# A CIN and MLP tower on one core: X0 kept in DRAM by field, six units of 16 samples, and stores of two transfers placed anew

**Profiler page.** The page is one execution under the profiler, slowest core; times in us unless marked ns, Lnnn a source line. Parts: engine busy times, 40 slices in busy tenths (PEclk is TensorE's granted clock), DMA queues, the critical chain, the costliest instruction groups (busy, mean ns, idle before and its releaser), DMA issues.

```text
span 208.7 us, 4516 instructions
## 1 busy us (share of the span) xinstructions
PE 178.4 (85%) x1790; PEld 120.6 (58%) x1790; DVE 146.2 (70%) x107; ACT 79.9 (38%) x277; POOL 103.1 (49%) x100
## 2 busy tenths in 40 slices
PE   0094887697889898949799999999999998899995
PEld 0083866475465667527466666667667675556541
DVE  1003786669898979297979899899999978610213
ACT  3000338525435353520616445364554545620310
POOL 3777877787878778787877877700000000000000
PEclk9999699999999999999999999999999999999999
DMA  4374865857898676876869978995779300000000
GB/s 112 76 168 101 237 187 144 207 154 192 233 250 196 158 188 159 186 184 160 231 128 252 245 170 199 223 253 138 201 191 288 100 0 3 0 3 0 0 0 0
DMA packets 30631, 30.88 MB, mean 148 GB/s; under 512 B 16818, under 2 KB 24114, under 8 KB 30611
## 3 DMA queue, kind: packets, MB, share of 16 engines
q1 hardware_dynamic: 14674, 28.25, 48.1%
q10 hardware_dynamic: 12864, 1.55, 5.5%
q0 software_dynamic: 3072, 0.79, 5.1%
HBM read 29.01 MB, written 1.57 MB: 147 GB/s over the span
## 4 chain that ended last, share of the span: by engine, by line
PE 37%; POOL 37%; issue 11%; DMA 8%; DVE 3%; ACT 1%; SPq 1%; ACTq 0%; DVEq 0%
POOL emb L205 37%; PE x_ps L327 16%; PE x_ps L431 3%; PE ps L361 3%; DMA emb<-table,idx_sb 3%; PE ring L315 3%; PE x_ps L303 3%; PE x_ps L414 3%; DMA ax<-x_rows 2%; PE ring L368 2%; DVE z L233 2%; DMA x_rows<-emb 2%; PE ring L425 2%; PE ps L347 1%; ACT bd L491 1%
## 5 line engine op out<-in xcount | busy, mean ns | idle before, releaser
L205 POOL DMA_INDIRECT emb<-table,idx_sb x96 | 102.9, 1071 | 31.8 <-issue 28.9
L233 DVE TENSOR_TENSOR z<-ring,ax 128x2048 f32<-128x2048 f32 (+1 forms) x54 | 108.3, 2047 | 14.1 <-PE ring L315 14.0
L327 PE MATMUL x_ps<-z,w_sb 128*64 128x256 f32 (+1 forms) x864 | 95.4, 364 | 11.0 <-DVE z L233 7.2
L327 PEld LDWEIGHTS x_ps<-z,w_sb 128*64 128x64 f32 x864 | 60.2, 140 | 37.4 <-ACT x_sb L446 11.5
L219 DVE TENSOR_TENSOR z<-ax,rx 128x1536 f32<-128x1536 f32 (+1 forms) x18 | 28.4, 1576 | 21.7 <-DMA rx<-x_rows 12.1
L491 ACT ACTIVATE bd<-ps,mask_sb 128x96 f32<-128x96 f32 (+1 forms) x144 | 35.4, 438 | 0.3 <-PE ps L338 0.2
L446 ACT ACTIVATE x_sb<-x_ps 128x256 f32<-128x256 f32 (+1 forms) x36 | 13.1, 370 | 48.8 <-PE x_ps L303 37.9
L303 PE MATMUL x_ps<-z,w_sb 128*64 128x256 f32 (+1 forms) x216 | 24.1, 357 | 3.2 <-DVE z L219 3.2
L315 PE MATMUL ring<-x_sb,sel_sb 32*128 32x256 f32 (+1 forms) x288 | 18.9, 377 | 2.1 <-ACT x_sb L446 1.1
L303 PEld LDWEIGHTS x_ps<-z,w_sb 128*64 128x64 f32 x216 | 14.8, 137 | 9.8 <-DVE z L219 4.7
L446 ACT ACTIVATE x0i<-x0c 32x128 f32<-32x128 f32 (+1 forms) x54 | 16.4, 304 | 10.2 <-issue 9.8
(11 more groups left out here) (31 smaller groups left out, 44.1 us busy)
## 6 DMA issues: line engine op xcount, KB each, us to landing
ax<-x_rows SPq DMA_DIRECT2D x23, 384.0 KB
rx<-x_rows SPq DMA_DIRECT2D x23, 384.0 KB
rx<-x_rows SPq DMA_DIRECT2D x18, 192.0 KB
ax<-x_rows SPq DMA_DIRECT2D x18, 192.0 KB
emb<-table,idx_sb POOLq DMA_INDIRECT x96, 2.6
w_sb<-w SPq DMA_DIRECT2D x2, 384.0 KB, 5.0
x_rows<-emb ACTq DMA_DIRECT2D x14, 48.0 KB, 4.0
x0c<-x_rows SPq DMA_DIRECT2D x14, 48.0 KB
```

The source lines that it names most:

```text
L205: nc.gpsimd.indirect_dma_start(out=emb[:, g, :], out_offset=None, in_=table[:, :], in_offset=bass.IndirectOffsetOnAxis(ap=idx_sb[:, g:g + ...
L233: nc.vector.tensor_tensor(z2[:, u % 2, i, 0:J * n * D].rearrange("p (j s n) -> p j s n", j=J, s=2), right[:, :, :, 0:n // 2 * D], left, AL ...
L327: mm = nc.tensor.matmul(x2_ps[s * H:(s + 1) * H, 0:ns], w1_sb[:, i, j], z2[:, u % 2, i, at], start=(i == 0 and j == 0), stop=(i == I - 1 a ...
```

**Old kernel.**

| | us |
|---|---|
| time, median of 3 runs (lowest to highest) | 210.27 (209.67 to 211.22) |
| profiled execution: its time / its span | 210.52 / 208.7 |
| TensorE busy | 178.4 (85%) |
| VectorE busy | 146.2 (70%) |
| ScalarE busy (sorting `x0c` into `x0i`: 16.4) | 79.9 (38%) |
| GpSimd busy, 96 gathers, the last at about 133 us | 103.1 (49%) |
| TensorE busy from 80 to 90 / 90 to 100 / 100 to 110 us | 8.24 / 8.39 / 8.95 |
| TensorE busy from 130 to 140 / 140 to 150 us | 10.00 / 9.91 |
| VectorE idle before the layer 1 product, no engine as releaser | 8.6 in 7 waits, longest 3.7 |
| SyncE waiting for `x_rows<-emb` (stores) ahead of a load | 72.9 in 15 waits |
| store queue q10 | 12,864 packets, 1.55 MB |
| load queue q1 | 14,674 packets, 28.25 MB |

**Computes.**

```python
e = stack([tbl_f[ids[:, f]] for f in range(24)], axis=1)       # (512, 24, 16), gathered rows, X0
Xk, outs = e, []
for W in (W0, W1, W2):                                         # each to H = 64
    Wr = W.reshape(24, Xk.shape[1], 64)
    Xk = einsum("bfd,bhd,fho->bod", e, Xk, Wr)
    outs.append(Xk.sum(axis=2))
h = concatenate([concatenate(outs, axis=1), dense_ctx], axis=1)  # (512, 208)
h = maximum(h @ W_top1 + b_top1, 0)                            # 512 wide
h = maximum(h @ W_top2 + b_top2, 0)                            # 256 wide
y = h @ W_top3
```

**Modification.** The first 96 samples are now six units of 16, so there are 19 units instead of 18. `x0_rows` holds a unit by field: 24 rows of n samples x 16, and the rows of fields 0 to 7 once more behind them. A store is two DMAs (three blocks of fields, then the first block again), both on ScalarE's queue, with pieces of 128 bytes for a unit of 32; before it was three DMAs with pieces of 192, 128 and 64 bytes. A load of `rx` is three DMAs and one of `ax` three, with rows of 2,048 bytes for a unit of 32; before there were mostly two and two, with 3,072 bytes. The third load brings X0 straight into the layout `x0i` (96 partitions x 512 bytes for a unit of 32), so that ScalarE's sorting copies, and the zeroing of `x0i`, go; it has four buffers, freed by the turn on TensorE, where `x0c` had six. `z1` and `z2` read plain contiguous rows. The stores have new places in ScalarE's stream. The weights, ids and `w2` are laid out on the host to fit.

```diff
--- before.py
+++ after.py
@@ -7,25 +7,24 @@
 
 B, F, D = 512, 24, 16
 H = 64
-SMALL = 4
-SIZES = [16] * SMALL + [32] * 14
+SMALL = 6
+SIZES = [16] * SMALL + [32] * 13
 UNITS = len(SIZES)
 STARTS = [sum(SIZES[:u]) for u in range(UNITS)]
 LAST = UNITS - 1
 SWITCH = 7
 WARM = 10
 FIRST_STORES = 3
-START_STORES = {0: 3, 1: 4, 6: 9, 7: 10, 8: 11}
-MID_STORES = {4: 7, 5: 8, 8: 12, 9: 13, 10: 14, 11: 15, 12: 16, 13: 17}
-END_STORES = {2: 5, 3: 6}
-PIECES = [1] + [2] * 3 + [4] * 3 + [2] * 11
+EARLY_STORES = {0: 3, 1: 4, 3: 6, 4: 7, 7: 10, 8: 11, 9: 12}
+LATE_STORES = {1: 5, 5: 8, 6: 9, 9: 13, 10: 14, 11: 15, 12: 16, 13: 17, 14: 18}
 UB = max(SIZES)
 NS = UB // 2 * D
 NU = 2 * NS
 U, V, I, J = 8, 16, 3, 4
 ROW = UB * I * D
+BO = 16
 COLS = B * F // 128
-AXB, RXB, XCB = 4, 3, 6
+AXB, RXB, X0B = 4, 3, 4
 GB = 8
 FH = F // 2
 GC = (FH + 1) * GB
@@ -43,9 +42,9 @@
 
         return I * u + i + 1
 
-    def landed(u, buffers):
-
-        return 16 * sum(PIECES[w] for w in range(u % buffers, u + 1, buffers))
+    def landed(u, buffers, transfers):
+
+        return 16 * transfers * (u // buffers + 1)
 
     with ExitStack() as ctx:
         def sb(name, shape, dt=f32):
@@ -77,8 +76,7 @@
-        x0c = sb("x0c", [U * 4, XCB, GB, I, D])
-        x0i = sb("x0i", [I * 32, GB, D])
+        x0i = sb("x0i", [F * UB // GB, X0B, GB * D])

@@ -123,59 +120,53 @@
         block = ctx.enter_context(nc.Block())
 
         def rows_of(u):
-            m = SIZES[u] * I * D
-            return x0_rows[u][0:V * m].rearrange("(v m) -> v m", m=m)
-
-        def store(eng, u, parts=(0, 1)):
+
+            m = SIZES[u] * D
+            return x0_rows[u][0:(F + U) * m].rearrange("(f m) -> f m", m=m)
+
+        def store(eng, u):
 
             n = SIZES[u]
-            eng.wait_ge(gathered[u], 16 * I * n // 16)
+            nb = n // BO
+            eng.wait_ge(gathered[u], 16 * I * nb)
             first = STARTS[u] * F // 128
-            src = emb[:, first:first + I * n // 16].rearrange("p (h i) d -> p h (i d)", i=I)
-            dst = rows_of(u).rearrange("(c h a) (b n) -> c (a b) h n", c=2, h=n // 16, b=n)
-            if 0 in parts:
-                eng.dma_start(dst[0], src).then_inc(stored[u], 16)
-            if 1 in parts:
-                eng.dma_start(dst[1][:, :, 0:2 * D], src[:, :, D:3 * D]).then_inc(stored_again[u], 16)
-                eng.dma_start(dst[1][:, :, 2 * D:3 * D], src[:, :, 0:D]).then_inc(stored_again[u], 16)
+            src = emb[:, first:first + I * nb].rearrange("p (i b) d -> p i (b d)", i=I)
+            dst = x0_rows[u][0:(F + U) * n * D].rearrange("(i p x) -> p i x", i=I + 1, x=nb * D)
+            eng.dma_start(dst[:, 0:I], src).then_inc(stored[u], 16)
+            eng.dma_start(dst[:, I], src[:, 0]).then_inc(stored[u], 16)
 
         @block.sync
         def _(sp):
             def load(u):
 
-                m = SIZES[u] * I * D
+
+                m = SIZES[u] * D
                 rows = rows_of(u)
-                piece = m // PIECES[u]
-                parts = [slice(k * piece, (k + 1) * piece) for k in range(PIECES[u])]
-
-                def by_v():
-                    sp.wait_ge(stored[u], 16)
-                    sp.wait_ge(stored_again[u], 32)
-                    if u >= RXB:
-                        sp.wait_ge(z1_done, u - RXB + 1)
-                    for at in parts:
-                        src = rows[:, at].rearrange("v (a n) -> v a n", a=1).to_broadcast([V, U, piece])
-                        sp.dma_start(rx[:, u % RXB, at], src).then_inc(rx_in[u % RXB], 16)
-
-                def by_u():
-                    sp.wait_ge(stored[u], 16)
-                    if u >= AXB:
-                        sp.wait_ge(z2_done, products(u - AXB, I - 1))
-                    for at in parts:
-                        src = rows[0:U, at].rearrange("(a u) n -> a u n", a=1).to_broadcast([V, U, piece])
-                        sp.dma_start(ax[:, u % AXB, at], src).then_inc(ax_in[u % AXB], 16)
-
-                if u == 0:
-                    by_u()
-                    by_v()
-                else:
-                    by_v()
-                    by_u()
-                if u >= XCB:
-                    sp.wait_ge(x0_sorted, u - XCB + 1)
-                q = SIZES[u] // GB
-                sp.dma_start(x0c[0:q * U, u % XCB].rearrange("p b i d -> p (b i d)"),
-                             rows[0:U].rearrange("u (q n) -> q u n", q=q)).then_inc(x0c_in[u % XCB], 16)
+
+                def by_v(i):
+                    src = rows[i * U:i * U + V].rearrange("v (a n) -> v a n", a=1)
+                    sp.dma_start(rx[:, u % RXB, i * m:(i + 1) * m],
+                                 src.to_broadcast([V, U, m])).then_inc(rx_in[u % RXB], 16)
+
+                def by_u(i):
+                    src = rows[i * U:(i + 1) * U].rearrange("(a u) n -> a u n", a=1)
+                    sp.dma_start(ax[:, u % AXB, i * m:(i + 1) * m],
+                                 src.to_broadcast([V, U, m])).then_inc(ax_in[u % AXB], 16)
+
+                sp.wait_ge(stored[u], 32)
+                if u >= RXB:
+                    sp.wait_ge(z1_done, u - RXB + 1)
+                for i in range(I):
+                    by_v(i)
+                if u >= AXB:
+                    sp.wait_ge(z2_done, products(u - AXB, I - 1))
+                for i in range(I):
+                    by_u(i)
+                if u >= X0B:
+                    sp.wait_ge(x0_turned, u - X0B + 1)
+                k = F * SIZES[u] // GB
+                sp.dma_start(x0i[0:k, u % X0B], rows[0:F].rearrange("f (q n) -> (f q) n", n=GB * D))\
+                    .then_inc(x0i_in[u % X0B], 16)
 
             sp.dma_start(ids_sb[:], ids).then_inc(ids_in, 16)
             sp.dma_start(w0a_sb[:], w0a).then_inc(w0_in, 16)
@@ -184,7 +175,6 @@
             sp.dma_start(sel_sb[:], sel).then_inc(consts_in, 16)
             sp.dma_start(eye_sb[:], eye).then_inc(consts_in, 16)
             sp.dma_start(w1_sb[:], w1).then_inc(w1_in, 16)
-            store(sp, 0, parts=(1,))
             for u in range(UNITS):
                 load(u)
             for dst, src in ((w2_sb, w2), (wt1a_sb, wt1[0:128]), (wt1b_sb, wt1[128:2 * H + H + D]),
@@ -212,13 +202,13 @@
             def layer1(u):
                 n = SIZES[u]
                 m = n * I * D
-                dve.wait_ge(rx_in[u % RXB], landed(u, RXB))
-                dve.wait_ge(ax_in[u % AXB], landed(u, AXB))
+                dve.wait_ge(rx_in[u % RXB], landed(u, RXB, I))
+                dve.wait_ge(ax_in[u % AXB], landed(u, AXB, I))
                 if u >= 2:
                     dve.wait_ge(l1_done, u - 1)
-                nc.vector.tensor_tensor(z1[:, u % 2, :, 0:n * D].rearrange("p i (b d) -> p i b d", d=D),
-                                        ax[:, u % AXB, 0:m].rearrange("p (b i d) -> p i b d", i=I, d=D),
-                                        rx[:, u % RXB, 0:m].rearrange("p (b i d) -> p i b d", i=I, d=D),
+                nc.vector.tensor_tensor(z1[:, u % 2, :, 0:n * D],
+                                        ax[:, u % AXB, 0:m].rearrange("p (i x) -> p i x", i=I),
+                                        rx[:, u % RXB, 0:m].rearrange("p (i x) -> p i x", i=I),
                                         ALU.mult).then_inc(z1_done, 1)
 
             def layer2(u, i):
@@ -330,14 +320,14 @@
                     mm.then_inc(l2_done, 1)
 
             def x0_by_column(u):
-                pe.wait_ge(x0_sorted, u + 1)
+                k = F * SIZES[u] // GB
+                pe.wait_ge(x0i_in[u % X0B], landed(u, X0B, 1))
                 if u >= 1:
                     pe.wait_ge(bd_done, u)
                 if u >= 2:
                     pe.wait_ge(g_copied, u - 1)
-                mm = nc.tensor.transpose(ps7[:, 4 * GC:4 * GC + I * 32], x0i[:].rearrange("p b d -> p (b d)"),
-                                         eye_sb[0:I * 32, 0:I * 32])
-                mm.then_inc(x0_turned, 1)
+                nc.tensor.transpose(ps7[:, 4 * GC:4 * GC + k], x0i[0:k, u % X0B], eye_sb[0:k, 0:k])\
+                    .then_inc(x0_turned, 1)
 
             def x2_by_column(u):
                 pe.wait_ge(x2_copied, u + 1)
...
@@ -348,9 +338,9 @@
                                              x2_sb[:, g * 128:(g + 1) * 128], eye_sb[:])
                 tp.then_inc(x2_turned, 1)
 
-            def outer_sums(u, built):
+            def outer_sums(u):
                 groups = SIZES[u] // 16
-                pe.wait_ge(bd_done, built)
+                pe.wait_ge(bd_done, min(u + 2, UNITS))
                 pe.wait_ge(x2t_copied, u + 1)
                 if u >= 1:
                     pe.wait_ge(g_copied, u)
...
@@ -467,28 +457,15 @@
                 m = SIZES[u] // 16 * 128
                 copy(x2t[:].rearrange("p g c -> p (g c)")[:, 0:m], ps6[:, 0:m]).then_inc(x2t_copied, 1)
 
-            def x0_sort(u):
-                q = SIZES[u] // GB
-                act.wait_ge(x0c_in[u % XCB], 16 * (u // XCB + 1))
-                if u == 0:
```

(65 more changed lines are left out.)

**After the run.** The kernel now needs 0.57% less time.

| | us |
|---|---|
| before, median of 15 runs (lowest to highest) | 209.39 (207.16 to 211.22) |
| changed, median of 15 runs (lowest to highest) | 207.97 (206.29 to 208.83) |
| ratio, 95% interval | 0.9943 (0.9916 to 0.9969) |
| profiled execution of the changed kernel: time / span | 207.5 / 205.7 |

The changed kernel is faster by about 0.6%; 1.9% was forecast. In a later comparison, in which the changed kernel ran again beside the kernel before, the ratio was 0.9799 (0.9723 to 0.9875). The two intervals do not meet, so one comparison places this change only to about 1%, and the traces have to say more. Ratios here compare fast executions alone and need not be the quotient of the medians; in the later comparison three of the changed kernel's six executions were slow, and the median of the other three is 207.25 us.

A forecast was written before the change was run, and what follows sets the result against it. The prediction took GpSimd's gathers, a store-load lockstep from 79 to 122 us, then a full TensorE to bound the kernel in turn. 210.3 - 6 + 2 gave about 206 us: 206.2 us, range 203.0 to 210.5.

The forecast's parts named there:

- a lockstep between 79 and 122 us: Four units there take 10.76 us each against 8.85, since each load waits for a store; 7.6 us lost.
- one for one: Store packets seem to advance one for one with load packets on the DMA engines, so the store ends with the load.
- the forecast's 4.3 us for a store: 512 store packets beside 2,048-byte load packets: by packet count, the wait of 9.6 us falls to about 4.3 us.
- ScalarE's freed copies: ScalarE's three sorting copies a unit go; it is idle half the time, so that gives nothing by itself.
- most of the 7.6 us back, about 6: Between 79 and 122 us, loads come 2 to 4 us earlier and about 6 us of the loss is regained.
- the way to the other side: Unchanged load bytes set the 10 us period; only added costs remain, about 213 us. Slower overall had chance 0.12.
- The cost of the added small unit, 2 us: Early stage: two units of 16 at 5.5 us each replace one of 32, 11.0 against about 9, some 2 us more.
- The last stage: After 122 us TensorE is full at 8.85 us a unit; the matmuls and the tower's tail are untouched.
- -6 and +2: Terms of the sum 210.3 - 6 + 2: the regained wait between 79 and 122 us, and the added small unit's cost.

The follow-up runs named there:

- the two edits: Changed kernel with SWITCH = 8 in place of 7: 206.31 us, 0.9835; changed kernel with the store of unit 9 earlier in ScalarE's stream: 206.04 us, 0.9804.

**Why the gain came, and why it was a third of the forecast.**

**The main cause of the gain is that the stores are through sooner beside the loads, because the load packets are 2,048 bytes in place of 3,072.** The forecast read a lockstep between 79 and 122 us in the kernel before: the store of the next unit is issued just behind a unit's load, its small packets share the 16 DMA engines with load packets of 3,072 bytes, it lands when the load ends, 9.6 us later, and only then is the next load issued, while TensorE needs about 8.85 us a unit. The runs bear this out. With nothing but the load packets cut to 2,048 bytes, each load in three DMAs instead of two, the kernel before took 205.76 us, 0.9846 of its time (0.9766 to 0.9926). From the issue of a store to the load that waits for it, for four stores in a row from 79 us on, the profiled executions have:

| us | first | second | third | fourth |
|---|---|---|---|---|
| before | 9.6 | 9.3 | 9.7 | 4.9 |
| before, load packets of 2,048 bytes | 5.8 | 5.6 | 6.8 | 6.5 |
| changed | 7.5 | 5.1 | 5.2 | 7.3 |

The Trainium skill's page "DMA: Bandwidth & Descriptors", in the section on queues, rings and completion order, has each DMA engine take turns between the queues it has work for, packet by packet. The traces agree in part: the same 816 packets of a store were through within 4 us beside 2,048-byte load packets and needed 7.5 us beside 3,072-byte ones. But they went beside 569 load packets there and 398 here, not one for one as the forecast had it, and the first of the changed kernel's stores above moved nothing for its first 4 us, while a load went that had been issued with the one before it still in flight. So the forecast's 4.3 us for a store was too short; 5.1 to 7.5 us were measured. What the smaller number of store packets (544 on the queue instead of 816) gives by itself, no run shows.

**ScalarE's freed copies are not the cause, as forecast.** With three copies a unit put back the changed kernel took 207.35 us, 0.9911 (0.9862 to 0.9961) of the kernel before, where the changed kernel had 0.9943 and 0.9799 in two comparisons.

**The step that failed is the size of the gain: "most of the 7.6 us back, about 6".** From sample 96 to the last unit the changed kernel gained 3.5 us in one trace and 2.6 us in another. Two things were mis-sized. First, the 7.6 us were counted over four units, one of which is the unit of the switch, where layer 1 goes from one unit ahead to two, so that its products for two units are made. That is work and no loss: with hardly a wait in it, in the kernel before with 2,048-byte load packets, this unit still took 10.3 us, 1.4 us over the 8.85 us of the others. Second, the largest single wait, 3.7 us of VectorE for the data of unit 9 at the switch, was counted as won and was not: the changed kernel has 3.0 us there, and 4.4 us in its second trace. The switch stands at unit 7 in both kernels; with one unit more in front that is 32 samples earlier, and the data are asked for earlier too. The new layout with the old units, switch and store places had a wait of 1.0 us there and gained 4.9 us from sample 96 to the last unit, near the forecast. The forecast priced the delay that it saw and did not move the new order through the switch. The gain that did come lies in the units behind it: 8.6, 8.7, 10.1 and 8.6 us changed, where the kernel before had 9.7, 9.8 and 9.4 us, and 9.8 us for one unit more ahead of the switch.

**What the wait at the switch consists of is mostly the time of the load itself.** A load of a big unit is 1.57 MB and took 8.6 us from issue to product. The store of unit 9 put earlier brought the load's issue forward from 70.1 to 66.9 us, and it took 10.9 us, with 2.5 us of wait left. The switch to two units ahead moved one unit later only moved the wait (1.7 and 1.0 us in the next two units) and paid for it with one more unit at the slower early pace. With half of the load bytes left out from unit 9 on, and the three DMA issues that moved them, the load still began at 70.2 us and the wait was 0.2 us; the kernel took 205.74 us where the changed one took 207.25. Bytes and issues are not told apart by that run. The forecast had named the bytes of the loads as the way to the other side; here packets hold the loads back behind the switch, and the load's own time at it.

**The cost of the added small unit, 2 us, was wrong too.** Sample 96 was reached at 57.14 us before, at 57.67 and 56.52 us in two traces of the changed kernel, and at 57.78 us with the new layout and the old four small units. The two small units did cost more than the big one, 13.3 against 10.3 us from sample 64 to 96, as forecast. But sample 64 was reached 2.4 us sooner, since the step ahead of it, in which the first unit behind is prepared, took 5.5 us with a small unit there and 8.1 us with a big one. The first layer 2 product of sample 64, before and changed:

```profile
46.83 4.49 DVE L233 TENSOR_TENSOR z<-ring,ax 128x2048 f32<-128x2048 f32 x2 [1.97 <-PE ring L315]
```

```profile
44.41 2.35 DVE L223 TENSOR_TENSOR z<-ring,ax 128x1024 f32<-128x1024 f32 x2 [0.98 <-PE ring L305]
```

Two errors of the sum, -6 and +2, thus partly cancelled, and that is luck. Between the two profiled executions 3.0 us are gained, between the medians 1.4 us: the profiled execution of the kernel before was 1.1 us over its median, that of the changed kernel 0.5 us under its own.

**The last stage was as forecast.** The last six units took 53.06 before and 53.03 us after, and the rest of the program 35.9 us in both.

What stays open: why two comparisons of the same two kernels gave 0.9943 and 0.9799. Also whether the unit plan (six small units, the switch left at 7, the new places of the stores) costs anything in time: the new layout with the old plan took 1.4 to 2.4 us less than the changed kernel from sample 96 to the last unit, each from single traces, but its time, 0.9841 (0.9775 to 0.9907), lies between the two comparisons of the changed kernel. Stores of 64-byte pieces lost 2.3% (1.0231, 1.0177 to 1.0285); TensorE waited there for ScalarE's copies behind two further DMA issues a unit, so that run does not price the packets.

**What to carry to other kernels.**

When a small store must land before a large load can be issued, and another load is in flight, count the packets of both queues: cutting the large one's packets was worth as much here as a new layout, and is one number to try. When lost time is counted, take out what is extra work, and run the change's new order through the step that holds the longest wait; a stall that is bound by the load's own time stays when an issue is only moved. And before a difference of 1% between two small edits is believed, look whether it lies in the stretch that the edit touches.

**What the runs showed of the hardware.**

TensorE's granted clock fell to half for a moment in the early stage in seven of the ten profiled executions, from about 20 to 22 us on, a few us after the first matmuls of layer 1 (17.2 us before, 17.6 changed), for 3 to 7 us. From 20 to 25 us the kernel before and the changed one had (windows of TensorE: stretch, busy, granted clock, DMA):

```profile
20.00:25.00 5.00, 3.65 (x41) 0.66 0.82 207
```

```profile
20.00:25.00 5.00, 3.97 (x38) 0.50 0.83 212
```

and the kernel with the store of unit 9 moved, whose code is the same up to there:

```profile
20.00:25.00 5.00, 3.38 (x57) 1.00 0.81 204
```

A mean of 0.5 is the 1.2 GHz level for the whole 5 us, 1.0 is 2.4 GHz. Where it stayed full, the second small unit's layer 2 began at 25.4 us, in the changed kernel at 27.4 us, and sample 96 was reached at 55.96 against 57.67 us. This 1.7 us is larger than the whole measured difference of the medians, 1.4 us. It is not shown that the clock made the two edits look like gains: of the changed kernel's fifteen executions the one with a full mean clock took 207.72 us, close to the median of 207.97.

The same thing can follow a long wait later on, though it did not follow the changed kernel's wait of 4.38 us. With ScalarE's copies put back, VectorE waited 4.94 us for the data of unit 9, TensorE was busy for 1.59 us of the 5 us from 75 us on, and its clock fell right after:

```profile
75.00:80.00 5.00, 1.59 (x16) 1.00 1.05 317
80.00:85.00 5.00, 4.83 (x30) 0.66 0.64 168
```
